# One PSUM bank for the work after a chunk, two for the picks, and left-over rows summed in pairs

## The edit

The post uses one bank (`post_ps`), so that its second projection is made after the first has been copied out, and the tables of the next layer are made for one step after the other instead of two beside each other (up to step 23 instead of 17). The bank that comes free gives the picks two banks, used by turns. PE sums two rows, one after the other, at the tick of the second (into two halves of one bank), and DVE adds both then, now four ticks after the second row instead of three after each. ACT makes the columns of a group before the relu of a tick's row, not after it. The diff, cut to its core:

```diff
-ADD_LAG = 3
+ADD_LAG = 4
 POST_AT = 4
-POST_STEPS = 20
+POST_STEPS = (24, 18)
...
+        self.pair_at = {self.tau[r]: r for r in range(self.rows) if r % 2 or r == self.rows - 1}
+        self.end = max(self.ticks + POST_AT + POST_STEPS[0], self.tau[-1] + ADD_LAG + 1)
+        self.floor = [CHUNK * sum(self.post_tick(c) < self.tau[min(r | 1, self.rows - 1)] + ADD_LAG for c in range(self.chunks))
+                      for r in range(self.rows)]
...
-        dense_ps, picked, summed = ps[:, 0:4, :], ps[:, 4, :], ps[:, 5, :]
-        post_a, post_b = ps[:, 6, :], ps[:, 7, :]
+        dense_ps, picked, summed, post_ps = ps[:, 0:4, :], ps[:, 4:6, :], ps[:, 6, :], ps[:, 7, :]
+        spare_a, spare_b = ps[:, 6, :], ps[:, 7, :]
...
-                    mm(post_a[:, 0:w], w_m2[:, layer, :], at_chunk(acc, c), start=True, stop=False)
-                    mm(post_a[:, 0:w], bm2_row[:, layer, :], deg[:, 0:w], start=False, stop=True).then_inc(agg_ready, 1)
-                    mm(post_b[:, 0:w], w_uh[:, layer, :], hc[:, 0:w], start=True, stop=False)
+                    mm(post_ps[:, 0:w], w_m2[:, layer, :], at_chunk(acc, c), start=True, stop=False)
+                    mm(post_ps[:, 0:w], bm2_row[:, layer, :], deg[:, 0:w], start=False, stop=True).then_inc(agg_ready, 1)
                 elif k == 4:
                     pe.wait_ge(agg_kept, n + 1)
-                    mm(post_b[:, 0:w], w_ua[:, layer, :], agg_s[:, 0:w], start=False, stop=True).then_inc(upd_ready, 1)
+                    mm(post_ps[:, 0:w], w_uh[:, layer, :], hc[:, 0:w], start=True, stop=False)
+                    mm(post_ps[:, 0:w], w_ua[:, layer, :], agg_s[:, 0:w], start=False, stop=True).then_inc(upd_ready, 1)
                 elif k == 5:
                     pe.wait_ge(u_ready, norm(layer, c, 0) + 1)
-                    mm(post_a[:, 0:w], averager[:, :], u_s[:, 0:w], start=True, stop=True).then_inc(mean_ready, 1)
+                    mm(post_ps[:, 0:w], averager[:, :], u_s[:, 0:w], start=True, stop=True).then_inc(mean_ready, 1)
                 elif k == 7:
...
-                elif k == 11 and layer == 0:
+                    scales(norm(layer, c, 0), w, post_ps)
+                elif layer == 0 and k in (11, 17) and 2 * c + k // 17 < NS:
+                    m = 2 * c + k // 17
                     pe.wait_ge(h_ready, NC + n + 1)
-                    nat(1, 2 * c, post_a)
-                    if 2 * c + 1 < NS:
-                        nat(1, 2 * c + 1, post_b)
-                elif k == 13 and layer == 0:
-                    less_hi(NS + 2 * c, post_a)
-                    if 2 * c + 1 < NS:
-                        less_hi(NS + 2 * c + 1, post_b)
-                elif k == 15 and layer == 0:
-                    less_mid(NS + 2 * c, post_a)
-                    if 2 * c + 1 < NS:
-                        less_mid(NS + 2 * c + 1, post_b)
-                elif k == 17 and layer == 0:
-                    pe.wait_ge(parts_ready, NS + 2 * c + 1)
-                    b_turned(1, c, post_a)
-                elif k == 11:
+                    pe.wait_ge(parts_ready, NS + m)
+                    nat(1, m, post_ps)
+                elif layer == 0 and k in (13, 19) and 2 * c + k // 19 < NS:
+                    less_hi(NS + 2 * c + k // 19, post_ps)
+                elif layer == 0 and k in (15, 21) and 2 * c + k // 21 < NS:
+                    less_mid(NS + 2 * c + k // 21, post_ps)
+                elif k == 23 and layer == 0:
+                    pe.wait_ge(parts_ready, NS + min(2 * c + 2, NS))
+                    b_turned(1, c, post_ps)
...
-                        if n:
-                            pe.wait_ge(pre_ready, n)
+                        if n >= 2:
+                            pe.wait_ge(pre_ready, n - 1)
                         for t in range(CAP_TILES):
                             at = ((r % BATCH) * CAP_TILES + t) * TILE
-                            last = mm(picked[:, t * FEAT:(t + 1) * FEAT], oh_t[:, q, at:at + TILE], b_win[:, n % ROW_SLOTS, :],
+                            last = mm(picked[:, n % 2, t * FEAT:(t + 1) * FEAT], oh_t[:, q, at:at + TILE], b_win[:, n % ROW_SLOTS, :],
                                       start=True, stop=True)
                         last.then_inc(picked_ready, 1)
...
                     def sum_up(r):
-                        n, q = layer * R + r, (layer * NB + r // BATCH) % 2
+
+                        n, k = layer * R + r, layer * NB + r // BATCH
+                        first = n - r % 2
                         pe.wait_ge(msg_ready, n + 1)
-                        pe.wait_ge(ohe_ready, layer * NB + r // BATCH + 1)
-                        if n:
-                            pe.wait_ge(added, n)
-                        for t in range(CAP_TILES):
-                            last = mm(summed[:, 0:SPAN], pre[:, n % PRE_SLOTS, t * FEAT:(t + 1) * FEAT],
-                                      oh_e[:, q, (r % BATCH) * CAP_TILES + t, :], start=(t == 0), stop=(t == CAP_TILES - 1))
-                        last.then_inc(summed_ready, 1)
+                        pe.wait_ge(ohe_ready, k + 1)
+                        if first:
+                            pe.wait_ge(added, first)
+                        for m in range(first, n + 1):
+                            j = m - layer * R
+                            for t in range(CAP_TILES):
+                                last = mm(summed[:, j % 2 * SPAN:(j % 2 + 1) * SPAN], pre[:, m % PRE_SLOTS, t * FEAT:(t + 1) * FEAT],
+                                          oh_e[:, k % 2, j % BATCH * CAP_TILES + t, :], start=(t == 0), stop=(t == CAP_TILES - 1))
+                            last.then_inc(summed_ready, 1)
 
                     for u in range(P.end):
                         if u < U:
                             dense(u)
                         if u in P.row_at:
                             pick(P.row_at[u])
-                        if u - SUM_LAG in P.row_at:
-                            sum_up(P.row_at[u - SUM_LAG])
+                        if u - SUM_LAG in P.pair_at:
+                            sum_up(P.pair_at[u - SUM_LAG])
...
                     for u in range(P.end):
+                        g = group_at(u)
+                        if g is not None and g + 2 < NG:
+                            hot(g + 2)
                         if u in P.row_at:
                             n = layer * R + P.row_at[u]
                             act.wait_ge(pre_ready, n + 1)
                             go(pre[:, n % PRE_SLOTS, :], pre[:, n % PRE_SLOTS, :], ACT.Relu).then_inc(msg_ready, 1)
-                        g = group_at(u)
-                        if g is not None and g + 2 < NG:
-                            hot(g + 2)
...
-                        V.tensor_tensor(pre[:, n % PRE_SLOTS, :], rows[:, n % ROW_SLOTS, :], picked[:, 0:CAP], ALU.add
+                        V.tensor_tensor(pre[:, n % PRE_SLOTS, :], rows[:, n % ROW_SLOTS, :], picked[:, n % 2, 0:CAP], ALU.add
...
-                    def add_row(r):
+                    def add_rows(r):
                         n = layer * R + r
-                        if r % BATCH == 0:
-                            starts[:] = load_starts(r, BATCH)
                         dve.wait_ge(summed_ready, n + 1)
-                        change_acc(added, n + 1)
-                        at = bass.ds(starts[r % BATCH], SPAN)
-                        V.tensor_tensor(acc[:, at], acc[:, at], summed[:, 0:SPAN], ALU.add
-                                        ).then_inc(added, 1)
+                        for j in range(r - r % 2, r + 1):
+                            if j % BATCH == 0:
+                                starts[:] = load_starts(j, BATCH)
+                            change_acc(added, layer * R + j + 1)
+                            at = bass.ds(starts[j % BATCH], SPAN)
+                            V.tensor_tensor(acc[:, at], acc[:, at], summed[:, j % 2 * SPAN:(j % 2 + 1) * SPAN], ALU.add
+                                            ).then_inc(added, 1)
...
-                        if u - ADD_LAG in P.row_at:
-                            add_row(P.row_at[u - ADD_LAG])
+                        if u - ADD_LAG in P.pair_at:
+                            add_rows(P.pair_at[u - ADD_LAG])
```

More of the change, by code:

```diff
@@ L74, in __init__ @@
         self.row_at = {t: r for r, t in enumerate(self.tau)}
-        self.end = max(self.ticks + POST_AT + POST_STEPS, self.tau[-1] + ADD_LAG + 1)
-        self.floor = [CHUNK * sum(self.post_tick(c) < t + ADD_LAG for c in range(self.chunks)) for t in self.tau]
+        self.pair_at = {self.tau[r]: r for r in range(self.rows) if r % 2 or r == self.rows - 1}
+        self.end = max(self.ticks + POST_AT + POST_STEPS[0], self.tau[-1] + ADD_LAG + 1)
+        self.floor = [CHUNK * sum(self.post_tick(c) < self.tau[min(r | 1, self.rows - 1)] + ADD_LAG for c in range(self.chunks))
+                      for r in range(self.rows)]
         self.fb_groups = -(-edges // FB_GROUP)
@@ L95, in post_of @@
```

(54 more changed lines are left out.)

18 lines of the change are left out of this document (9 added, 9 removed).

## What the kernel has to compute

```python
row, col = src, dst
h = x @ W_enc.T + b_enc
for l in range(2):
    m = jnp.concatenate([h[row], h[col]], axis=-1)
    m = relu(m @ Wm1[l].T + bm1[l])
    m = m @ Wm2[l].T + bm2[l]
    agg = segment_sum(m, col, num_segments=6250)
    upd = jnp.concatenate([h, agg], axis=-1) @ Wu[l].T + bu[l]
    h = layer_norm(h + upd, gamma[l], beta[l])
out = layernorm(x + h @ W_out.T + b_out)
```

## Where the time went without the edit

| | |
|---|---|
| median of 3 runs | 2601.74 us (2600.61 to 2602.14) |
| profiled execution | 2586.67 us, span 2584.8 us |
| PE busy | 2029.8 us (79%) |
| DVE busy | 2117.4 us (82%) |
| ACT busy | 1559.6 us (60%) |
| GpSimd (POOL) busy | 1236.3 us (48%) |
| mean granted TensorE clock | 0.784 of full speed |

### Profiler output for the unedited kernel

The page is one execution under the profiler, slowest core; times in us unless marked ns, Lnnn a source line. Parts: engine busy times, 40 slices in busy tenths (PEclk is TensorE's granted clock), DMA queues, the critical chain, the costliest instruction groups (busy, mean ns, idle before and its releaser), DMA issues. The chain is left out here.

```text
span 2584.8 us, 34827 instructions
## 1 busy us (share of the span) xinstructions
PE 2029.8 (79%) x11206; PEld 1511.7 (58%) x11206; DVE 2117.4 (82%) x2983; ACT 1559.6 (60%) x1538; POOL 1236.3 (48%) x1094
## 2 busy tenths in 40 slices
PE   6839887738788878888888784787887888888887
PEld 3428777726566665655666563565655656565565
DVE  9998899948878878786887762699898989888884
ACT  2400000047777778776777763587787877777773
POOL 2000000057656657465665612676676766666640
PEclk7555555567978879797887786689899999889886
DMA  4411000075555555465555535565555556555541
GB/s 167 136 49 37 28 25 12 3 247 158 169 152 173 176 162 170 149 177 161 173 155 161 166 83 185 163 179 168 161 169 154 164 164 179 163 169 162 157 116 36
DMA packets 209244, 360.53 MB, mean 139 GB/s; under 512 B 83101, under 2 KB 134561, under 8 KB 209057
## 3 DMA queue, kind: packets, MB, share of 16 engines
q1 hardware_dynamic: 128538, 241.89, 30.4%
q0 software_dynamic: 34560, 70.85, 10.9%
q10 hardware_dynamic: 45960, 45.49, 5.2%
HBM read 311.84 MB, written 46.25 MB: 139 GB/s over the span
## 5 line engine op out<-in xcount | busy, mean ns | idle before, releaser
L597 POOL DMA_INDIRECT rows<-a_table,src_ix x1080 | 1223.3, 1133 | 1261.9 <-issue 877.4
L853 PE MATMUL ps<-oh,a_win 128*128 128x508 f32 (+1 forms) x2548 | 903.8, 469 | 201.8 <-ACT oh L1097 93.6
L853 PEld LDWEIGHTS ps<-oh,a_win 128*128 128x128 f32 x2548 | 502.9, 219 | 379.3 <-issue 128.1
L1097 ACT ACTIVATE oh<-oh,part 128x2032 fp32r<-128x2032 f32 (+3 forms) x338 | 612.9, 1813 | 11.0
L1095 ACT ACTIVATE oh<-tb,part 128x2032 fp32r<-128x2032 bf16 (+3 forms) x338 | 608.5, 1800 | 10.9 <-issue 7.2
L1423 DVE TENSOR_TENSOR t_sum<-ps,bt_c 128x1016 f32<-128x1016 f32 (+3 forms) x442 | 495.5, 1125 | 48.7 <-PE ps L853 48.2
L1447 DVE SCALAR_TENSOR_TENSOR d_acc<-t_sum,d_acc 128x1016 f32<-128x1016 f32 (+2 forms) x416 | 469.0, 1127 | 10.1
L1113 ACT ACTIVATE pre<-pre 128x384 f32<-128x384 f32 x360 | 186.8, 520 | 393.5 <-DVE pre L1463 363.2
L879 PEld LDWEIGHTS ps<-oh_e,pre 128*128 128x128 f32 x2160 | 328.6, 217 | 34.0 <-issue 7.0
L879 PE MATMUL ps<-oh_e,pre 128*128 128x42 f32 x2160 | 322.3, 297 | 10.2 <-ACT pre L1113 5.2
L1475 DVE TENSOR_TENSOR acc<-acc,ps 128x42 f32 x360 | 70.1, 195 | 240.0 <-PE ps L879 236.3
(11 more groups left out here) (169 smaller groups left out, 1923.2 us busy)
## 6 DMA issues: line engine op xcount, KB each, us to landing
tb<-t_dram SPq DMA_DIRECT2D x288, 508.0 KB
lrel_w<-lrel_dram SPq DMA_DIRECT2D x90, 384.0 KB
rows<-a_table,src_ix POOLq DMA_INDIRECT x1080
ap_dram<-a_parts ACTq DMA_DIRECT2D x50, 256.0 KB
a_win<-ap_dram SPq DMA_DIRECT2D x14, 896.0 KB, 17.2
b_win<-b_table SPq DMA_DIRECT2D x360, 31.5 KB
b_table<-b_parts ACTq DMA_DIRECT2D x100, 84.0 KB
a_table<-a_full ACTq DMA_DIRECT2D x50, 128.0 KB, 2.3
```

The lines of the kernel that those rows point to most:

```text
L597: pool.indirect_dma_start(out=rows[:, n % ROW_SLOTS, t * FEAT:(t + 1) * FEAT], out_offset=None, in_=a_table[layer][:, :], in_offset=bass.I ...
L853: last = mm(out, a_win[:, s, t, :], oh[:, gg % OH_SLOTS, at:at + w], start=(t == 0), stop=(t == A_PARTS - 1 and not mixed))
L1097: go(made, made, ACT.Relu, bias=part[:, 5:6], scale=-1.0).then_inc(oh_ready, 1)
```

## Forecast, written ahead of the run

It took DVE as the busiest of three nearly even engines, its idle time nearly lost time. 118 us regained at the additions less 25 us for the single bank gave 93 us, so 2509 us, between 2435 and 2590 us.

## Measured

Change in run time: -4.6%.

The changed kernel takes 2477.24 us (median of 4 runs, 2465.81 to 2492.70) beside 2601.18 us for the kernel before: a ratio of 0.9542, 95% interval 0.9476 to 0.9608. The profiled execution has a span of 2464.0 us against 2584.8 us. Most of the 120.8 us lies in the first layer: the second layer's first B split starts at 1512.4 us instead of 1594.9 us, the first layer's at 534.6 and 534.7 us, so 82 us fall to the first layer (and its end) and 38 us to the second.

A forecast was written before the change was run, and what follows sets the result against it.

The forecast's parts named there:

- the gain of 93 us: Whole kernel: 118 us back from DVE's wait at the additions, less 25 us for the single bank after a chunk.
- main term: DVE's additions: asking four ticks after the row instead of three returns half of the 236 us wait, 118 us.
- part of the wait moves to DVE's wait for a dense unit: First layer, PE busy 245 of 300 us: not all 236 us return; dense-unit wait, 48.2 us, takes part.
- the 126.2 us that PE stood for DVE at the picks: PE's picks, single bank: this wait shortens, but overlaps the addition's wait, so nothing is added for it.
- ScalarE's 363.2 us of waiting for DVE's rows: ScalarE's rows ahead of columns: this wait shortens, but overlaps the addition's wait, so nothing is added.
- The term for a single bank after a chunk: Work after 26 chunks: one projection waits for a copy, costing 40 us if wholly exposed, 25 us taken.
- The way to the other side: DVE meets after-chunk waits, paired sums wait for ScalarE's second row; single bank outweighs lag: 2640 us; slower 0.12.

## Looking back

### Why the prediction was right in its time and wrong in its reason

It forecast 2509 us, between 2435 and 2590 us, and 2477.24 us were measured; the gain of 93 us that it summed up is three quarters of the 124 us. But the sum was right by chance: its main term, 118 us for DVE's addition coming a tick later, was of the wrong part.

**The step that failed: half of DVE's 236 us at the additions comes back because DVE asks a tick later.** With the later addition alone the kernel took 2594.02 us, a ratio of 0.9978 (0.9939 to 1.0017). The wait fell from 236.3 to 3.7 us, and DVE's waits for dense units rose from 48.2 to 184.3 us and from 14.8 to 65.9 us, while PE stood 121.8 us at its sums for DVE's last addition. The wait was the place where DVE, ahead of PE, was held, not what set the pace. The prediction had allowed for such a move ("part of the wait moves to DVE's wait for a dense unit") and took half; it was nearly all, and the time stayed. Nor did the lag alone help with the rest of the change in place: with two pick banks and rows summed singly the kernel took 2461.76 us at three ticks and 2500.49 us at four.

**The main cause: the second PSUM bank of the picks.** A pick is PE's selection of a left-over row's B columns into a PSUM bank, which DVE empties when it adds them to the gathered A rows. The prediction saw the 126.2 us that PE stood for DVE at the picks and folded them into the addition's wait as overlapping. They close a ring between the two engines: PE's next pick stood until DVE had added the last row, and sums that DVE waited for later stood behind that pick in PE's order. With everything of the change but the lag and the pairs the kernel took 2461.76 us; with its picks put back in a single bank, and nothing else, 2554.48 us, 93 us more (ratios 0.9453 and 0.9819), with PE's wait at the pick up from nothing to 138.6 us and DVE's at the addition from 126.9 to 217.7 us. So the ring is 91 us of DVE's wait at the addition and not all of it. The single bank's trace agrees: 100 us of those 217.7 us came after such a stand of PE in the tick of the sum or in one of the two before, and 118 us did not. PE's busy time rose too, from 1991.9 to 2056.0 us for the same matmuls; whether that is a part of the cause or only came with the waits was not separated. The Trainium skill ("PSUM — Partial Sum Buffer", section "PSUM bank collisions raise a hardware error") has the rule to guard PSUM with semaphores by bank, and says that two engines on different banks run clean. The traces show the price of such a guard on one bank and what a second bank saves, 138.6 us of PE's waiting for DVE against none; no run here lets the two meet in a bank.

**The second part: ScalarE's order.** The prediction named ScalarE's 363.2 us of waiting for DVE's rows, with columns that could be made meanwhile, but added nothing for it, as overlapping the addition's wait. Columns ahead of the row alone took 2560.75 us, 38 us less than the kernel before; with the columns put back behind the row, the changed kernel took 2522.95 us, 46 us more. PE's wait for columns was 93.6 us before and 64.4 us with this alone. The Trainium skill ("TensorE: Matmul & The Clock Gate", section "Architectural detail: the array is 16× 32×32, not 1× 128×128") says that ScalarE takes its instructions strictly in order. The trace agrees: columns, which need nothing of DVE, came late behind a relu that does, and PE's wait for them fell by those 29 us.

**The term for a single bank after a chunk had the wrong sign.** It was put at 25 us of cost. Measured together with its new order of steps, and all else equal, it was 20 us less with the addition at four ticks (2543.28 to 2523.74 us), and 6 us less at three (2560.75 to 2554.48 us); the intervals of the ratios overlap in both, so a gain is not certain, but no cost of 25 us was seen. DVE's update did wait longer (50.9 us in the changed kernel, 16.1 before), but that was no loss of the whole.

**The lag and the pairs bring nothing together.** With three ticks and single sums the kernel took 2461.76 us, with four ticks and pairs 2477.24 us; the intervals of their ratios, 0.9393 to 0.9514 and 0.9476 to 0.9608, overlap a little. Either without the other is slower than neither: four ticks and single sums took 2500.49 us, where PE stands 137.5 us for DVE's addition in the one bank of the sums, and three ticks with pairs 2532.95 us, where DVE stands 143.7 us for the sums and PE 109.6 us for DVE at the dense units. Why pairs cost 71 us at three ticks is not settled beyond these rows.

**The way to the other side did not occur.** The prediction's rival, 2640 us, had DVE held by the work after a chunk and the paired sums held by ScalarE's relu of the second row. The first wait did grow, from 16.1 to 50.9 us, without a loss of the whole. The second did not appear: PE waits 2.5 us at the sums, for DVE.

From the kernel before, the path that the runs measured is: columns 38 us, one bank after a chunk about 6 us (within the noise), the second pick bank 93 us, lag and pairs none or some 15 us back. In another order the shares differ: with four ticks and single sums in place the second pick bank brought 23 us only (2523.74 to 2500.49 us); there PE stood for DVE only 59.6 us at the picks with a single bank, and some 137 us at the sums with either. The second pick bank was not tried without the columns' new order or beside two banks for the post, for which the eight PSUM banks leave no room.

### What to carry to other kernels

When two engines wait for each other (PE 126 us for DVE, DVE 236 us for PE), the longer wait need not be the one to remove: look for the buffer that closes the ring, here a single PSUM bank between a pick and the addition that empties it, and give it a second one. Asking later for a result moves a wait but does not open the ring. Parts of a change that look helpful in the profile should each be taken out of the finished kernel once: here two of them, the later addition and the pairs, were worth nothing together, though undoing the first alone cost 56 us and undoing the second alone 23 us by the medians (15 us by the ratios, within the noise). On an engine that works in order, put what waits for no one ahead of what waits.

### What was not expected of the hardware

The granted TensorE clock of the prologue differs between executions, with no effect on the prologue's time. The page's 40 slices of the kernel before (PE's busy tenths, granted clock in tenths):

```profile
...
PE   6839887738788878888888784787887888888887
...
PEclk7555555567978879797887786689899999889886
```

and of the kernel with the lag alone, whose prologue is the same:

```profile
...
PE   6839887738887878877879884778888888887887
...
PEclk9999999997978888888897876799889899888897
```

In slices 2 to 8 the clock is at 5 tenths of full speed (about the 1.2 GHz level) in the one and at 9 tenths or more (about the 2.4 GHz level) in the other, with the same busy digits of PE up to there; the first layer's first B split starts at 534.7 and 534.8 us. DVE was the busier engine there (477.1 of the first 520 us in both, PE 392.1 and 393.8 us), and even PE's own matmuls are no shorter in the record: the two most frequent kinds of the prologue took 262 and 206 ns at the lower level and 263 and 207 ns at the higher. Why the level in the record does not show in them, no run here tells. So the mean granted clock of a run (0.784 and 0.883 here, with spans of 2584.8 and 2589.5 us) says little about its time: the four timed runs of the changed kernel had 0.807, 0.906, 0.899 and 0.826 and took 2465.81, 2473.93, 2492.70 and 2480.56 us. Nor does the clock by itself explain the gain in the first layer, where it rose from 0.85 to 0.91 between 1000 and 1300 us: with the lag undone it was 0.91 between 700 and 1300 us as well, and that kernel took 56 us longer.
